# Three rounded passes in place of one full-precision product: the first graph layer of a fused graph network

## The chip, the cores and the metric

The kernel runs on one core of one Trainium2 chip. The metric is the device time of one execution in microseconds (us); lower is better. TensorE (PE, with its weight loads as PEld) multiplies, VectorE (DVE), ScalarE (ACT) and GpSimd (POOL) do elementwise work, SyncE (SP) issues DMAs. DVE and ACT can read PE's results in PSUM; PSUM has eight banks here, each used as a tile of 128 x 512 float32.

## The reference, cut to what matters

The program is a chain of four graph networks on `x` (64 x 128 x 128), with residual sums and layer norms. The change touches the third network's first layer only. With `x` the normed result of the convolution before it:

```
h = relu(einsum('ts,bsh->bth', adj, x @ Wg0 + bg0))     # first layer
h = relu(einsum('ts,bsh->bth', adj, h @ Wg1 + bg1))     # second layer
for p in 1..4:  # an LSTM over windows of p steps, its last state replaces rows of h
    last = lstm_last(Wih[p-1], Whh[p-1], bih[p-1], bhh[p-1], windows(h, p))
```

The kernel uses `adj @ (x @ Wg0 + bg0) = (adj @ x) @ Wg0 + rowsum(adj) * bg0`: it mixes the rows first and multiplies by `Wg0` behind that. The last term is `B0`, made ahead.

## The kernel before, in words

Each engine has its own program, written out by hand as stages. The 64 graphs are cut into NT = 16 tiles of TB = 4 graphs, TC = 512 columns. `in_turns` writes turns u = 0, 1, 2, ...; in turn u each listed stage (delay d, stage) handles tile t = u - d, in the order of the list. The engines meet at semaphores only.

The parts of the program follow each other: weights and preparation, the first network (0 to about 100 us), the convolution network (to about 188 us), the two graph layers (186 to 247.5 us), the LSTM recurrence (to about 508 us), then scores, softmax and output layer. The graph layers are not apart from the convolution: their stages are appended with an offset of `LAYERS_AT = 18` turns, so turns 18 to 21 hold the tail of the convolution as well. On PE and POOL the convolution's stages come first in a turn, on ACT and DVE the layers' stages come first.

The stages of the layers, for tile t (delay in brackets):

- PE: `mix1` (0) multiplies four blocks of `XS` by `adjT` into `pAg`; `prod1` (1) multiplies `ag` by `Wg0s` into `pH1`; `prod2` (3) multiplies `h1` by `Wg1s` into `pG`; `mix2` (4) multiplies `gs` by `adjT` into `pH2`. In a turn the order is mix1, prod2, prod1, mix2.
- ACT: `c1` (1) copies `pAg` to `ag`; `r1` (2) is a relu on `h1`; `high` (5) writes the rounded relu of `pH2` to `T_hi`; `log_picked` (3, once) needs a table load.
- DVE: `a1` (1) adds `B0`; `a2` (3) adds the second bias; `low` (5) writes what the rounding in `high` left over to `T_lo`; `sum_picked` (2, once).

`prod1` is one product in full float32. The profile shows it as two matmul instructions of 128 x 512 and two weight loads (line L1040). The LSTM (L1257) and the convolution's row mixing (L924 to L926) already work with three rounded passes, high times high, high times low, low times high, on operands of type F32R.

The convolution's stages that share these turns: on DVE `shift1` (5: two reciprocals and one more small operation) and `stats1` (4: a sum `z`, then statistics); on ACT `apply1` (6: three activations of 128 x 128) and `root1` (5: a square root); on PE `product` (4) and `mix` (3).

Far ahead of all this, POOL splits two other matrices into rounded and remaining parts (L582, L583), within a block that ends for all engines at about 61 us; SP issues the loads of `W3s`, `Wg0s`, `Wg1s` and two biases (semaphore `w_in`) at tile 10 of the same block.

Of the kernel before, what the change touches and what calls it, by code (L numbers as in the profile page):

```python
# [5 lines left out]
ALU = mybir.AluOpType  # L6
ACT = mybir.ActivationFunctionType
AX = mybir.AxisListType
F32 = mybir.dt.float32
F32R = mybir.dt.float32r  # L10
I32 = mybir.dt.int32

P = 128
NB = 64
TB = 4
TC = TB * P
# [264 lines left out]
def adj_resnorm_kernel(nc, x, adj, W1, b1, g1, be1, W2, b2, g2, be2, W3, bias3, Wg0, bg0, Wg1, bg1,  # L281
# [5 lines left out]
    with Scope(nc) as top:  # L287
# [7 lines left out]
        WQV_hi, WQV_lo = sb("WQV_hi", [P, 2 * P], F32R), sb("WQV_lo", [P, 2 * P], F32R)  # L295
# [25 lines left out]
        zero_scope = Scope(nc)  # L321
        zero_scope.__enter__()
        high_scope = Scope(nc, "right")
        high_scope.__enter__()
        picked_rows = high_scope.sb("picked_rows", [P, EC, P])
        dst1h = high_scope.sb("dst1h", [P, EC, P])
        adjT = zero_scope.sb("adjT", [P, P])
        W3s = zero_scope.sb("W3s", [P, 3, P])
        bias3_all = zero_scope.sb("bias3_all", [P, P])
        Wg0s = zero_scope.sb("Wg0s", [P, P])  # L330
# [6 lines left out]
        splitT_hi = zero_scope.sb("splitT_hi", [P, 3, P], F32R)  # L337
        splitT_lo = zero_scope.sb("splitT_lo", [P, 3, P], F32R)
# [23 lines left out]
        splitT = hidden_scope.sb("splitT", [P, 3, P])  # L362
# [141 lines left out]
        with Scope(nc) as sc:  # L504
# [23 lines left out]
            with nc.Block() as block:  # L528
# [25 lines left out]
                @block.gpsimd  # L554
                def _(pool):
                    link = Chain(pool, pool_chain)
                    pool.iota(iota_i[:, :], pattern=[[1, NE]], base=0, channel_multiplier=0)
                    link(pool.iota(iota_ci[:, :], pattern=[[P, EC]], base=0, channel_multiplier=1))
                    pool.wait_ge(idx_in, 64)
                    pool.tensor_copy(iota_row[:, :], iota_i[:, :])  # L560
                    pool.tensor_copy(iota_col[:, :], iota_ci[:, :])
                    for i in range(2):
                        pool.tensor_copy(idx_row[:, i, :], idx_row_i[:, i, :])
                        link(pool.tensor_copy(idx_col[:, :, i], idx_col_i[:, i, :]))

                    pool.tensor_scalar(key_row[:, :], idx_row[:, 0, :], float(NE), None, ALU.mult)
                    link(pool.tensor_scalar(key_col[:, :], idx_col[:, :, 0], float(NE), None, ALU.mult))
                    pool.tensor_tensor(key_row[:, :], key_row[:, :], iota_row[:, :], ALU.add)
                    link(pool.tensor_tensor(key_col[:, :], key_col[:, :], iota_col[:, :], ALU.add))
                    for c in range(EC):  # L570
                        pool.tensor_scalar(lower[:, c, :], key_row[:, :], key_col[:, c:c + 1], None, ALU.is_lt).then_inc(lower_ok, 1)
                        for i in range(2):
                            link(pool.tensor_scalar(spread[:, i, c, :], ones[:, :], idx_col[:, c, i:i + 1], None, ALU.mult))
                    pool.wait_ge(rank_ok, 1)
                    for c in range(EC):
                        link(pool.tensor_scalar(perm[:, c, :], iota_row[:, :], rank[:, c:c + 1], None, ALU.is_equal))
                    pool.engine_nop().then_inc(perm_ok, 1)
                    pool.wait_ge(part_used, 1)

                    for whole, hi, lo in ((splitT[:, :, :], splitT_hi[:, :, :], splitT_lo[:, :, :]),  # L580
                                          (WQV[:, :], WQV_hi[:, :], WQV_lo[:, :])):
                        link(pool.tensor_copy(hi, whole))  # L582
                        pool.tensor_tensor(lo, whole, hi.bitcast(F32), ALU.subtract)  # L583

                @block.tensor
                def _(pe):
# [230 lines left out]
        with Scope(nc) as sc:  # L817
            yT = sc.sb("yT_c", [P, 2, TC])
            z0 = sc.sb("z0", [P, 2, TB, P])
            x1 = sc.sb("x1", [P, 2, TB, P])  # L820
            x1_hi = sc.sb("x1_hi", [P, 2, TB, P], F32R)
            x1_lo = sc.sb("x1_lo", [P, 2, TB, P], F32R)
            mixed = sc.sb("mixed", [P, 2, 3, TB, P])
            z1 = sc.sb("z1", [P, 2, TB, P])
            ag = sc.sb("ag", [P, 2, TC])
            h1 = sc.sb("h1", [P, 2, TB, P])
            gs = sc.sb("gs", [P, 2, TB, P])

        high_scope.__exit__(None, None, None)

        PLACES = 6
        with Scope(nc) as sc:
# [169 lines left out]
        def graph_layers():  # L1002
# [1 line left out]
            picked_ok, log_ok, pool_chain = (late_scope.sem(n) for n in ("picked_ok", "log_ok", "pool_chain_d"))  # L1004
            pAg, pH1, pG, pH2 = (BANK[0], BANK[2]), (BANK[3], BANK[4]), (BANK[5], BANK[6]), (BANK[1], BANK[7])
            lo_done = h_low_done
            a_done, ag_done, g0_done, h1p_done, h1_done, g1_done, gs_done, m2_done, hi_done = (
                late_scope.sem(n) for n in ("a_done", "ag_done", "g0_done", "h1p_done", "h1_done", "g1_done", "gs_done", "m2_done", "hi_done_d"))

            def in_time(bank):  # L1010
                return bank[:, :].rearrange("p (b t) -> p t b", b=TB)
# [11 lines left out]
            def on_pe(pe):  # L1023
                def mix1(t, s, j, at):

                    if t == 0:
                        pe.wait_ge(z0_done, NT)
                    pe.wait_ge(x2_done, BA * (t + 1))
                    pe.wait_ge(x2p_done, (TB - BA) * (t + 1))
                    if late(t):  # L1030
                        pe.wait_ge(ag_done, t - 1)
                    for b in range(TB):
                        ins = pe.matmul(pAg[s][:, P * b:P * b + P], XS[:, TB * t + b, :], adjT[:, :], start=True, stop=True)  # L1033
                    ins.then_inc(a_done, 1)

                def prod1(t, s, j, at):
                    pe.wait_ge(ag_done, t + 1)
                    if late(t):
                        pe.wait_ge(h1p_done, t - 1)
                    pe.matmul(pH1[s][:, :], Wg0s[:, :], ag[:, s, :], start=True, stop=True).then_inc(g0_done, 1)  # L1040

                def prod2(t, s, j, at):
                    if t == 0:
                        pe.wait_ge(z1_done, NT)
                    pe.wait_ge(h1_done, t + 1)
                    if late(t):
                        pe.wait_ge(gs_done, t - 1)
                    for b in range(TB):
                        ins = pe.matmul(pG[s][:, P * b:P * b + P], h1[:, s, b, :], Wg1s[:, :], start=True, stop=True)  # L1049
                    ins.then_inc(g1_done, 1)  # L1050

                def mix2(t, s, j, at):
                    if t == 0:
                        pe.wait_ge(n1.sh_done, NT)
                    pe.wait_ge(gs_done, t + 1)
                    if late(t):
                        pe.wait_ge(lo_done, t - 1)
                    for b in range(TB):
                        ins = pe.matmul(pH2[s][:, P * b:P * b + P], gs[:, s, b, :], adjT[:, :], start=True, stop=True)  # L1059
                    ins.then_inc(m2_done, 1)  # L1060
                return [(0, mix1), (3, prod2), (1, prod1), (4, mix2)]

            def on_act(act):
                def c1(t, s, j, at):
                    act.wait_ge(a_done, t + 1)
                    if late(t):
                        act.wait_ge(g0_done, t - 1)
                    act.copy(ag[:, s, :], pAg[s][:, :]).then_inc(ag_done, 1)

                def r1(t, s, j, at):  # L1070
                    act.wait_ge(h1p_done, t + 1)
                    act.activation(h1[:, s, :, :], h1[:, s, :, :], ACT.Relu).then_inc(h1_done, 1)

                def high(t, s, j, at):
                    act.wait_ge(m2_done, t + 1)
                    act.activation(tile_in(H_hi, at), in_time(pH2[s]), ACT.Relu).then_inc(hi_done, 1)

                def log_picked(t, s, j, at):
                    if t == 0:
                        act.wait_ge(picked_ok, 1)  # L1080
                        act.activation(logs[:, :], picked[:, :], ACT.Ln, bias=log_eps[:, 0:1]).then_inc(log_ok, 1)
                return [(1, c1), (5, high), (2, r1), (3, log_picked)]

            def on_dve(dve):
                def a1(t, s, j, at):
                    dve.wait_ge(g0_done, t + 1)
                    if late(t):
                        dve.wait_ge(g1_done, t - 1)
                    dve.tensor_tensor(h1[:, s, :, :], pH1[s][:, :].rearrange("p (b d) -> p b d", b=TB),
                                      B0[:, :].unsqueeze(1).broadcast_to([P, TB, P]), ALU.add).then_inc(h1p_done, 1)  # L1090
# [13 lines left out]
                def sum_picked(t, s, j, at):  # L1104
                    if t == 0:
                        dve.wait_ge(dst_chain, EC)
                        dve.tensor_reduce(picked[:, :], dst1h[:, :, :], AX.X, ALU.add).then_inc(picked_ok, 1)
                return [(5, low), (3, a2), (1, a1), (2, sum_picked)]

            return on_pool, on_pe, on_act, on_dve  # L1110

# [589 lines left out]
```

## Time and profile before

| what | value |
|---|---|
| median of 3 runs | 672.73 us (672.26 to 676.31) |
| the profiled execution's own time | 672.57 us |
| its span | 670.6 us |
| PE, DVE, ACT, POOL busy over the span | 92%, 76%, 69%, 37% |
| mean granted TensorE clock | 0.968 of full speed |

Busy time is the share in which an engine had an instruction in work; records of matmuls overlap, since they are pipelined, so for PE the distance from one start to the next tells the cost. The span leaves out about 2 us that the device time has around it.

### The profile page before, as it was taken

To read this page: it belongs to the slowest core of one execution; us is meant where nothing else is said; L and a number is where in the kernel's file an instruction comes from. 1 tells how busy PE (TensorE), PEld (TensorE's weight loads), DVE (VectorE), ACT (ScalarE), POOL (GpSimd) and SP (SyncE) were. 2 spreads that over 40 slices of the span, in tenths; PEclk is the share of its full clock that TensorE was granted. 3 is DMA by queue.
4 is the path that set the end of the run, shared out by engine and by line. 5 is a ranking of instruction groups with operands and counts; after the bars stand their busy time and mean duration, and the time that the engine had idled before them with its cause. 6 is when DMAs were issued, how large, how long until landed. Compare 5 with 4: busy or idle time off the path is not lost.

```text
span 670.6 us, 11703 instructions
## 1 busy us (share of the span) xinstructions
PE 614.9 (92%) x3790; PEld 523.7 (78%) x3790; DVE 506.7 (76%) x1360; ACT 463.8 (69%) x861; POOL 246.8 (37%) x319
## 2 busy tenths in 40 slices
PE   6997968999999998989989999999996999899994
PEld 5874437999978886767768999987774888779893
DVE  4875876888755557878788888887777888659895
ACT  3875855889864458777877777766553789665666
POOL 4023307998910004344343333333435667300000
PEclk9998997999999998989999999999997999899998
DMA  5441001211000000000000000000000000001222
GB/s 154 146 139 31 0 14 50 61 51 48 2 1 1 1 1 1 0 0 0 0 1 1 1 0 1 1 0 1 1 0 1 2 7 4 12 6 41 64 79 79
DMA packets 32782, 16.90 MB, mean 25 GB/s; under 512 B 1964, under 2 KB 32728, under 8 KB 32728
## 3 DMA queue, kind: packets, MB, share of 16 engines
q1 hardware_dynamic: 31672, 15.69, 8.0%
q8 instruction: 29, 0.48, 0.3%
q10 hardware_dynamic: 1056, 0.52, 0.3%
q14 instruction: 25, 0.20, 0.1%
HBM read 11.76 MB, written 4.46 MB: 24 GB/s over the span
## 4 chain that ended last, share of the span: by engine, by line
PE 65%; DVE 10%; ACT 5%; issue 3%; POOL 2%; DMA 0%; DVEq 0%; ACTq 0%; SPq 0%; POOLq 0%
PE banks L1257 28%; PE banks L934 6%; PE banks L1540 4%; PE banks L1422 2%; DVE G L1293 2%; PE banks L1059 2%; PE banks L1411 2%; PE banks L1040 2%; PE banks L924 2%; PE banks L925 2%; PE banks L1049 2%; PE banks L1033 2%; PE banks L1528 2%; PE banks L926 2%; PE banks L1553 2%
## 5 line engine op out<-in xcount | busy, mean ns | idle before, releaser
L1267 ACT ACTIVATE G<-banks,lstm_b 128x512 f32<-128x512 f32 (+1 forms) x252 | 155.6, 636 | 63.7 <-PE banks L1257 53.3
L1257 PE MATMUL banks<-T_hi,WT_hi 128*128 128x512 f32 (+2 forms) x252 | 95.9, 380 | 11.5 <-POOL T_lo L1233 10.1
L1233 POOL TENSOR_TENSOR T_lo<-G,T_hi 128x512 f32 (+2 forms) x36 | 49.1, 1363 | 137.7 <-DVE T_hi L1296 137.7
L1257 PE MATMUL banks<-T_lo,WT_hi 128*128 128x512 f32 (+2 forms) x252 | 95.0, 377 | 0.0
L1257 PE MATMUL banks<-T_hi,WT_lo 128*128 128x512 f32 (+2 forms) x252 | 94.8, 376 | 0.0
L1236 POOL TENSOR_TENSOR S_lo<-G,S_hi 128x512 fp32r<-128x512 f32 (+1 forms) x36 | 45.5, 1264 | 78.2 <-DVE S_hi L1298 78.2
L1257 PEld LDWEIGHTS banks<-T_hi,WT_hi 128*128 128x128 f32 x252 | 48.1, 191 | 21.8 <-issue 9.0
L1293 DVE TENSOR_TENSOR G<-G 128x512 f32<-128x512 f32 (+1 forms) x72 | 45.1, 626 | 18.2 <-ACT G L1273 17.4
L143 DVE BATCH_NORM_STATS2 n_st<-z 128x6 f32<-128x128 f32 x256 | 55.8, 281 | 2.2
L1257 PEld LDWEIGHTS banks<-T_hi,WT_lo 128*128 128x128 f32 x252 | 48.2, 191 | 8.6
L1257 PEld LDWEIGHTS banks<-T_lo,WT_hi 128*128 128x128 f32 x252 | 48.1, 191 | 7.6
L1257 PE MATMUL banks<-S_hi,WT_hi 128*128 128x512 f32 (+1 forms) x144 | 52.0, 361 | 0.0
L1257 PE MATMUL banks<-S_hi,WT_lo 128*128 128x512 f32 (+1 forms) x144 | 51.9, 360 | 0.0
L1257 PE MATMUL banks<-S_lo,WT_hi 128*128 128x512 f32 (+1 forms) x144 | 51.7, 359 | 0.0
L1313 DVE TENSOR_TENSOR S_c<-G 128x512 f32<-128x512 f32 (+1 forms) x36 | 47.2, 1310 | 3.8
L1273 ACT ACTIVATE G<-S_c 128x512 f32<-128x512 f32 (+1 forms) x72 | 41.6, 577 | 9.4 <-DVE S_c L1313 9.0
L934 PE MATMUL banks<-W3s,mixed 128*128 128x128 f32 x384 | 45.5, 275 | 0.0
L1306 DVE TENSOR_TENSOR G<-G,S_c 128x512 f32<-128x512 f32 (+1 forms) x36 | 36.3, 1007 | 10.7 <-ACT G L1267 9.4
L934 PEld LDWEIGHTS banks<-W3s,mixed 128*128 128x128 f32 x384 | 44.3, 192 | 0.0
L958 ACT COPY mixed<-banks 128x384 f32<-128x384 f32 x64 | 30.7, 480 | 15.1 <-PE banks L926 13.2
L1316 DVE TENSOR_TENSOR S_c<-G 128x512 f32<-128x512 f32 (+1 forms) x36 | 27.2, 756 | 18.1 <-ACT G L1267 18.0
L1362 POOL TENSOR_SCALAR XS<-z,n_rs,n_sh 128x128 f32<-128x128 f32 x64 | 27.8, 449 | 28.2 <-DVE n_sh L165 28.1
(231 smaller groups left out, 1567.7 us busy)
## 6 DMA issues: line engine op xcount, KB each, us to landing
xs_c<-in_x_dram SPq DMA_DIRECT2D x16, 256.0 KB, 2.7
out_dram<-os_ SPq DMA_DIRECT2D x16, 256.0 KB, 2.3
xs_a<-in_x_dram SPq DMA_DIRECT2D x14, 256.0 KB, 3.0
Wn<-in_L_gnn_Wih_dram SPq DMA_DIRECT2D x4, 256.0 KB, 2.9
score_rows<-sT SPq DMA_DIRECT2D x64, 4.0 KB
Wn<-in_L_gnn_Whh_dram SPq DMA_DIRECT2D x3, 256.0 KB, 2.8
xs_a<-in_x_dram ACTq DMA_DIRECT2D x2, 256.0 KB, 3.6
eT<-score_rows SPq DMA_DIRECT2D x2, 128.0 KB, 2.0
```

The costliest lines, as they stand in the source:

```text
L143: dve.bn_stats(self.st[:, s, b, :], z[:, b, :]).then_inc(self.stats_done, 1)
L934: ins = pe.matmul(pO[s][:, P * b:P * b + P], mixed[:, s, k, b, :], W3s[:, k, :], start=(k == 0), stop=(k == 2))
L958: act.copy(mixed[:, s, :, b, :], pMx[b][:, 0:3 * P].rearrange("p (k i) -> p k i", k=3)).then_inc(mixed_done, 1)
L1233: pool.tensor_tensor(ts.windows(H_lo), h.rearrange("p (w b) -> p w b", b=GB), ts.windows(H_hi).bitcast(F32), ALU.subtract).then_inc(lo_don ...
L1236: pool.tensor_tensor(cols(S_lo[:, ts.place, :], ts), h, cols(S_hi[:, ts.place, :], ts).bitcast(F32), ALU.subtract).then_inc(lo_done, 1)
L1257: ins = pe.matmul(cols(pG[ts.slot][g], ts), w, h, start=(i == 0), stop=(i == len(parts) - 1))
L1267: act.activation(cols(G[:, ts.slot, g, :], ts), cols(pG[ts.slot][g], ts), ACT.Tanh if g == G_ else ACT.Sigmoid, bias=lstm_b[:, 4 * ts.pi + ...
L1273: act.activation(cols(G[:, ts.slot, G_, :], ts), cols(S_c[:, ts.place, :], ts), ACT.Tanh).then_inc(tanh_done, 1)
L1293: dve.tensor_tensor(h, cols(G[:, ts.slot, O, :], ts), cols(G[:, ts.slot, G_, :], ts), ALU.mult).then_inc(h_done, 1)
L1306: dve.tensor_tensor(f_, f_, cell, ALU.mult).then_inc(fc_done, 1)
L1313: dve.tensor_tensor(cell, f_, i_, ALU.add).then_inc(cell_done, 1)
L1362: pool.tensor_scalar(XS[:, TB * t + b, :], z2[:, s, b, :], n2.rs[:, s, b:b + 1], n2.sh[:, s, b:b + 1], ALU.mult, ALU.add).then_inc(x3_done, 1)
```

## The change

The rounded high part of the mixed rows is written by ACT (`c1` writes `ag_hi` instead of `ag`), the rest by a new DVE stage `agg_low`, first in DVE's turn. `prod1` becomes three F32R matmuls. POOL splits `Wg0s` once, at the end of its part of the early block, with a wait for the weights' five loads. Every stage from `prod1` on comes one turn later, so the layers take 22 turns and not 21. `mix1` and `prod1` wait for `agl_done` (the DVE stage) instead of `ag_done` (the ACT copy). The buffers `ag_hi`, `ag_lo`, `h1` and `gs` move to memory that the right-hand scope gave up.

```diff
+        Wg0_hi, Wg0_lo = zero_scope.sb("Wg0_hi", [P, P], F32R), zero_scope.sb("Wg0_lo", [P, P], F32R)
...
+                    def halves_of(whole, hi, lo):
                         link(pool.tensor_copy(hi, whole))
                         pool.tensor_tensor(lo, whole, hi.bitcast(F32), ALU.subtract)
+                    halves_of(splitT[:, :, :], splitT_hi[:, :, :], splitT_lo[:, :, :])
+                    halves_of(WQV[:, :], WQV_hi[:, :], WQV_lo[:, :])
+                    pool.wait_ge(w_in, 80)
+                    halves_of(Wg0s[:, :], Wg0_hi[:, :], Wg0_lo[:, :])
...
-            ag = sc.sb("ag", [P, 2, TC])
...
+            ag_hi = sc.sb("ag_hi", [P, 2, TC], F32R)
+            ag_lo = sc.sb("ag_lo", [P, 2, TC], F32R)
...
                     if late(t):
-                        pe.wait_ge(ag_done, t - 1)
+                        pe.wait_ge(agl_done, t - 1)
...
                 def prod1(t, s, j, at):
-                    pe.wait_ge(ag_done, t + 1)
+                    pe.wait_ge(agl_done, t + 1)
                     if late(t):
                         pe.wait_ge(h1p_done, t - 1)
-                    pe.matmul(pH1[s][:, :], Wg0s[:, :], ag[:, s, :], start=True, stop=True).then_inc(g0_done, 1)
+                    pe.matmul(pH1[s][:, :], Wg0_hi[:, :], ag_hi[:, s, :], start=True, stop=False)
+                    pe.matmul(pH1[s][:, :], Wg0_lo[:, :], ag_hi[:, s, :], start=False, stop=False)
+                    pe.matmul(pH1[s][:, :], Wg0_hi[:, :], ag_lo[:, s, :], start=False, stop=True).then_inc(g0_done, 1)
...
-                return [(0, mix1), (3, prod2), (1, prod1), (4, mix2)]
+                return [(0, mix1), (4, prod2), (2, prod1), (5, mix2)]
...
-                    act.copy(ag[:, s, :], pAg[s][:, :]).then_inc(ag_done, 1)
+                    act.copy(ag_hi[:, s, :], pAg[s][:, :]).then_inc(ag_done, 1)
...
-                return [(1, c1), (5, high), (2, r1), (3, log_picked)]
+                return [(1, c1), (6, high), (3, r1), (3, log_picked)]
...
+                def agg_low(t, s, j, at):
+                    dve.wait_ge(ag_done, t + 1)
+                    dve.tensor_tensor(ag_lo[:, s, :], pAg[s][:, :], ag_hi[:, s, :].bitcast(F32), ALU.subtract).then_inc(agl_done, 1)
...
-                return [(5, low), (3, a2), (1, a1), (2, sum_picked)]
+                return [(1, agg_low), (6, low), (4, a2), (2, a1), (2, sum_picked)]
```

The first place where the order differs is PE from turn 19 on (`XS` rows are mix1, `Wg0s` rows prod1, `Wg1s` rows prod2, `gs` rows mix2, `W3s` rows the convolution's last product). Before:

```order
L934 MATMUL banks<-W3s,mixed 128x128 x12
L1033 MATMUL banks<-adjT,XS 128x128 x4
L1040 MATMUL banks<-ag,Wg0s 128x512
L1033 MATMUL banks<-adjT,XS 128x128 x4
L1040 MATMUL banks<-ag,Wg0s 128x512
L1033 MATMUL banks<-adjT,XS 128x128 x4
L1049 MATMUL banks<-Wg1s,h 128x128 x4
L1040 MATMUL banks<-ag,Wg0s 128x512
```

And with the change:

```order
L943 MATMUL banks<-W3s,mixed 128x128 x12
L1042 MATMUL banks<-adjT,XS 128x128 x8
L1049 MATMUL banks<-ag_hi,Wg_hi 128x512
L1050 MATMUL banks<-ag_hi,Wg_lo 128x512
L1051 MATMUL banks<-ag_lo,Wg_hi 128x512
L1042 MATMUL banks<-adjT,XS 128x128 x4
L1049 MATMUL banks<-ag_hi,Wg_hi 128x512
L1050 MATMUL banks<-ag_hi,Wg_lo 128x512
L1051 MATMUL banks<-ag_lo,Wg_hi 128x512
L1042 MATMUL banks<-adjT,XS 128x128 x4
L1060 MATMUL banks<-Wg1s,h 128x128 x4
```

Two tiles are mixed in a row before the first product, each product is three rows, and the second layer begins one turn later.

The second place is DVE in turns 19 and 20 (`n_sd` and `n_sh` rows are shift1, `z` to `n_mv` stats1). Before:

```order
L1089 TENSOR_TENSOR h<-banks,B 128x512
L161 RECIPROCAL n_rs<-n_sd 128x4
L163 RECIPROCAL banks<-n_sd 128x4
L165 SCALAR_TENSOR_TENSOR n_sh<-n_mv,banks 128x4
L990 TENSOR_TENSOR z<-banks,XS 128x512
L143 BN_STATS n_st<-z 128x6 x4
L146 MEMSET n_spare 128x1
L148 BN_AGGR n_mv<-n_st 128x2 x4
L1089 TENSOR_TENSOR h<-banks,B 128x512
L1107 TENSOR_REDUCE picked<-dst1h 128x2
```

And with the change:

```order
L1098 TENSOR_TENSOR ag_lo<-banks,ag_hi 128x512
L161 RECIPROCAL n_rs<-n_sd 128x4
L163 RECIPROCAL banks<-n_sd 128x4
L165 SCALAR_TENSOR_TENSOR n_sh<-n_mv,banks 128x4
L999 TENSOR_TENSOR z<-banks,XS 128x512
L143 BN_STATS n_st<-z 128x6 x4
L146 MEMSET n_spare 128x1
L148 BN_AGGR n_mv<-n_st 128x2 x4
L1098 TENSOR_TENSOR ag_lo<-banks,ag_hi 128x512
L1104 TENSOR_TENSOR h<-banks,B 128x512
L1122 TENSOR_REDUCE picked<-dst1h 128x2
```

The convolution's last statistics stand behind the subtraction for tile 0 and no longer behind the first product; the subtraction for tile 1 stands behind those statistics.

## Rows read from the trace of the kernel before

**Rows 1.** The chain of waits, one full turn of the layers: start us, us, what.

```profile
207.40 0.89 PE banks L1059 x8
208.29 0.89 PE banks L1033 x8
209.18 0.89 PE banks L1049 x8
210.07 0.86 PE banks L1040 x2
210.93 0.89 PE banks L1059 x8
```

**Rows 2.** Timeline of DVE, one full turn: start us, us, engine line op [idle before].

```profile
208.95 0.69 DVE L1101 SCALAR_TENSOR_TENSOR T_lo<-banks,T_hi 128x512 fp32r<-128x512 f32 x1 [0.83 <-ACT T_hi L1076]
210.11 0.69 DVE L1096 TENSOR_TENSOR gs<-banks,bg_all 128x512 f32<-128x512 f32 x1 [0.47 <-PE banks L1049]
210.97 0.69 DVE L1089 TENSOR_TENSOR h<-banks,B 128x512 f32<-128x512 f32 x1 [0.17 <-PE banks L1040]
```

**Rows 3.** Timeline of PE, rounded passes of the LSTM, the first and the last of seven starts in a row.

```profile
248.04 0.39 PE L1257 MATMUL banks<-T_hi,WT_lo 128*128 128x512 f32 x1
...
249.44 0.40 PE L1257 MATMUL banks<-T_hi,WT_lo 128*128 128x512 f32 x1
```

**Rows 4.** Timeline of PE, turns 19 to 23, and the end of the layers.

```profile
189.54 1.06 PE L1033 MATMUL banks<-adjT,XS 128*128 128x128 f32 x8
...
195.43 1.12 PE L1040 MATMUL banks<-ag,Wg0s 128*128 128x512 f32 x2 [0.44 <-ACT ag L1068]
...
199.19 1.12 PE L1040 MATMUL banks<-ag,Wg0s 128*128 128x512 f32 x2 [0.85 <-ACT ag L1068]
...
246.57 1.16 PE L1059 MATMUL banks<-adjT,gs 128*128 128x128 f32 x8 [0.22 <-DVE gs L1096]
247.49 0.48 PE L1257 MATMUL banks<-T_hi,WT_hi 128*128 128x512 f32 x1
```

**Rows 5.** Timeline of DVE and ACT, the turns that hold the convolution's tail.

```profile
191.50 0.69 DVE L1089 TENSOR_TENSOR h<-banks,B 128x512 f32<-128x512 f32 x1 [5.26 <-PE banks L1040]
192.56 0.69 DVE L990 TENSOR_TENSOR z<-banks,XS 128x512 f32<-128x512 f32 x1
194.29 0.28 DVE L148 BATCH_NORM_AGGREGATE n_mv<-n_st 128x2 f32<-128x6 f32 x3
195.06 0.41 DVE L1107 TENSOR_REDUCE picked<-dst1h 128x2 f32<-128x256 f32 x1
...
188.71 0.28 ACT L153 ACTIVATE n_sd<-n_mv,eps 128x4 f32<-128x4 f32 x1
190.64 0.59 ACT L1068 COPY ag<-banks 128x512 f32<-128x512 f32 x1 [1.64 <-PE banks L1033]
195.93 1.28 ACT L1081 ACT_TABLE_LOAD   x1
197.42 1.25 ACT L966 ACTIVATE XS<-z,n_sh,n_rs 128x128 f32<-128x128 f32 x3
```

**Rows 6.** Timeline of POOL and SP in the early block.

```profile
40.40 0.72 POOL L583 TENSOR_TENSOR WQV_lo<-WQV,WQV_hi 128x256 fp32r<-128x256 f32 x1
61.10 1.83 POOL L766 TENSOR_SCALAR less<-srow,scol 128x256 f32<-128x256 f32 x2 [19.97 <-POOLq L528]
...
35.50 0.44 SPq L545 DMA_DIRECT2D bg_all<-in_L_gnn_bg_dram  x1
```

**Rows 7.** Busy time by stretch: us, PE, PEld, DVE, ACT, POOL busy, then clock.

```profile
290.00:292.00 2.00, 0.25 (x2) 0.20 (x2) 0.90 (x2) 2.00 (x5) 1.54 (x1) 1.00 0.00 0
292.00:296.00 4.00, 4.00 (x12) 3.06 (x12) 2.53 (x5) 3.20 (x6) 1.27 (x1) 0.60 0.00 0
343.00:346.00 3.00, 0.34 (x1) 0.30 (x2) 2.27 (x4) 2.37 (x5) 2.13 (x2) 1.00 0.02 5
346.00:349.00 3.00, 3.00 (x16) 2.58 (x15) 1.88 (x4) 2.44 (x5) 1.29 (x1) 1.00 0.00 0
```

More of the change, by code:

```diff
@@ L578, in _ @@
                     pool.wait_ge(part_used, 1)
-                    for whole, hi, lo in ((splitT[:, :, :], splitT_hi[:, :, :], splitT_lo[:, :, :]),
-                                          (WQV[:, :], WQV_hi[:, :], WQV_lo[:, :])):
+                    def halves_of(whole, hi, lo):
                         link(pool.tensor_copy(hi, whole))
                         pool.tensor_tensor(lo, whole, hi.bitcast(F32), ALU.subtract)
+                    halves_of(splitT[:, :, :], splitT_hi[:, :, :], splitT_lo[:, :, :])
+                    halves_of(WQV[:, :], WQV_hi[:, :], WQV_lo[:, :])
+                    pool.wait_ge(w_in, 80)
+                    halves_of(Wg0s[:, :], Wg0_hi[:, :], Wg0_lo[:, :])
                 @block.tensor
@@ L824, in adj_resnorm_kernel @@
             z1 = sc.sb("z1", [P, 2, TB, P])
-            ag = sc.sb("ag", [P, 2, TC])
+            after_c = nc.sbuf_base
+        high_scope.__exit__(None, None, None)
+        with Scope(nc) as sc:
+            sc.sb("under_ag", [P, (after_c - nc.sbuf_base) // 4])
+            ag_hi = sc.sb("ag_hi", [P, 2, TC], F32R)
+            ag_lo = sc.sb("ag_lo", [P, 2, TC], F32R)
             h1 = sc.sb("h1", [P, 2, TB, P])
             gs = sc.sb("gs", [P, 2, TB, P])
-        high_scope.__exit__(None, None, None)
         PLACES = 6
@@ L1006, in graph_layers @@
             lo_done = h_low_done
-            a_done, ag_done, g0_done, h1p_done, h1_done, g1_done, gs_done, m2_done, hi_done = (
-                late_scope.sem(n) for n in ("a_done", "ag_done", "g0_done", "h1p_done", "h1_done", "g1_done", "gs_done", "m2_done", "hi_done_d"))
+            a_done, ag_done, agl_done, g0_done, h1p_done, h1_done, g1_done, gs_done, m2_done, hi_done = (
+                late_scope.sem(n) for n in ("a_done", "ag_done", "agl_done", "g0_done", "h1p_done", "h1_done", "g1_done", "gs_done", "m2_done", "hi_done_d"))
             def in_time(bank):
```

## The prediction

> **What bounds the kernel now.** I read the chain of waits first, over the stretch of the graph layers. From about 201 to 244 us it never leaves PE: mix1, prod2, prod1, mix2, and again, with nothing between [rows 1]. A full turn goes from 207.40 to 210.93 us, 3.53 us, of which the three products in blocks of 128 columns take 0.89 each and prod1 takes 0.86. The timeline of DVE shows an engine that waits three times in that turn, 0.83 us for ACT's rounding, 0.47 and 0.17 us for PE, and has an operation of 0.69 us behind each wait [rows 2]. So in a full turn PE decides, and only what PE issues counts. Around the full turns it is otherwise: the timeline of PE has prod1 waiting for ACT's copy in turns 21 and 23 [rows 4], where the tail of the convolution shares DVE and ACT with the layers, and the last mix2 waits 0.22 us for DVE.
>
> **PE: three passes for one product.** Removed per tile: the full-precision product, 0.86 us. Added: three rounded passes of 512 columns. The same form, with new weights for each pass, runs in the LSTM: seven starts from 248.04 to 249.44 us at full clock, 1.40 / 6 = 0.233 us each [rows 3]. Three cost 0.70 us. That is 0.16 us less per tile and 16 x 0.16 = 2.56 us less over the tiles, all of it on PE's own path in the full turns. The bounds: 0.21 us per pass if the passes run as fast as a quarter of the 0.86 us (0.645 for three, 3.4 us gained in all), and 0.27 us per pass if the first of three also pays, in every tile, the 0.1 us by which a product behind a wait is longer (1.16 against 1.06 in [rows 4]): 0.80 for three, 1.0 us gained. I take 0.233, because it comes from the same instruction with its weight loads.
>
> A rule that gives another size: the Trainium skill, "FP8 and Floating Point Precision", TensorE Precision Notes, says that true FP32 is four passes through the array and a reduced one is one; "TensorE: Matmul & The Clock Gate", in "Wait — 56ns, not 53.3ns?", gives a start-to-start of N / 2.4 GHz plus about 2.5 ns, 215.7 ns at 512 columns. An estimate by these pages is three passes in 0.647 us and 3.4 us gained. The removed product agrees (0.86 is four times 0.215), the rounded rows do not (0.233), so the rows decide.
>
> **DVE: one more operation per tile.** agg_low reads PSUM and SBUF and writes 128 x 512, as `low` does: 0.69 us [rows 2], 16 times, 11 us of DVE. It stands first in DVE's turn. Its input, ag_hi, was copied early (mix1 is the first product of the turn before), so it can run in the 0.83 us in which DVE now waits for `high`. `high` follows mix2, the last product of the turn before, and doesn't move against PE's turn. With a turn of 3 x 0.89 + 0.70 = 3.37 us from mix1 to mix1, counted from its start: agg_low 0 to 0.69, `low` 0.83 to 1.52, a2 behind prod2 at about 2.0 to 2.7, a1 behind prod1 (ends 2.49, visible 0.2 later) 2.7 to 3.4. So DVE is just done when the next turn begins, and the next agg_low may slip by a few hundredths without touching `low`. Nobody waits for it in a hurry: agg_low ends 2.7 us ahead of the next mix1 that needs its bank, and its product is two thirds of a turn further. Cost in full turns: nothing, with about 0.1 us of cover.
>
> **ACT.** Same number of copies, in F32R: `high` writes that type in about the time that c1 takes now. Nothing.
>
> **The extra turn.** It adds no PE work. At the end the last turns hold two products each and then one; the same a2 stands ahead of the last mix2, so the 0.22 us wait [rows 4] stays.
>
> **The turns with the convolution's tail.** Before, DVE reaches shift1 and stats1 of the last tiles only behind a1 of tile 0, for which it waits 5.26 us until 191.50 [rows 5]. Now agg_low stands there, and its copy is early. So: root1 ends at 188.99, shift1 (0.43) at about 189.45, stats1 starts when the product is visible (189.54, where mix1 of tile 1 starts [rows 4], + 0.2) and takes the 2.01 us from 192.56 to 194.57 [rows 5]: done at 191.75, 2.8 us earlier. But PE gets new waits, on agg_low in place of the copy, and each is DVE's or ACT's queue:
> - mix1 of tile 3 needs agg_low of tile 1, behind stats1: 191.75 + 0.69 = 192.44. PE is there at 189.54 + 0.89 + 0.89 + 0.70 = 192.02. Wait 0.45.
> - mix1 of tile 4 needs agg_low of tile 2. ACT's copy of tile 1 ends at about 191.2 [rows 5], then apply1 (1.25), root1 (0.29) and the copy (0.59): 193.3; DVE has a1 (0.69), sum_picked (0.41) and shift1 ahead and starts at about 194.0, done 194.7. PE is there at 194.1. Wait 0.6.
> - mix1 of tile 5 needs agg_low of tile 3. ACT: relu (0.6), table load and logarithm (1.5), apply1 (1.25), copy (0.59): 197.2; subtraction done at 197.95. PE is there at 197.15. Wait 0.8.
>
> Together 1.85 us. Before, the two waits of prod1 cost PE 0.44 and 0.85 us [rows 4] and 0.1 us each for a product behind a wait, 1.5 us. Net 0.3 us worse. As a check on the whole: mix2 of tile 0 would start at 197.95 + 2 x 0.89 + 0.70 = 200.43 and end at 201.32. Left are 39 products of 0.89 and 12 prod1 of 0.70, 43.1 us, and 0.4 us for the waits near the end (0.22 in the row, 0.1 for the product behind it): the LSTM's first product at 244.8, against 247.49 [rows 4], 2.7 us earlier.
>
> **POOL and the loads.** POOL adds a cast and a subtraction of 128 x 128, each under the 0.72 us of the 128 x 256 one [rows 6], at 41.1 us; the fifth load is issued at 35.50 and needs some 5 us. POOL waits 20 us there for the block's end. Without that cover it would cost 1.2 us. Nothing.
>
> **Behind the layers** nothing changes, so all of it moves forward by the gain.
>
> **The sum.** -2.56 (passes) + 0.3 (waits in the tail) = -2.3; the count of what is left gives -2.7, as it starts from the end of the waits and rounds otherwise. I take the middle, -2.5: 672.57 - 2.5 = **670.1 us**. The profiled execution is 0.16 below the median of the runs, so a median may as well be 670.2.
>
> **The rivals.**
> - *The tail costs more (chance 0.17).* The three waits are estimates through two queues each. If each is 0.5 us longer, 1.5 us are gone: 671.6. For it: ACT and DVE are the ones that PE waits for there already. Against: stats1 comes 2.8 us earlier.
> - *The passes are as fast as a quarter of the full product (0.08).* 3.4 gained, less 0.3: 669.5. This is the size that the Trainium skill's two pages named above give.
> - *The clock falls elsewhere.* PE's idle 1.75 us of 290 to 292 is followed by a stretch of 4 us at a granted 0.60 (1.2 GHz for most of it), but the longer idle of 343 to 346 us by none [rows 7]. So a shift of 2.5 us may remove such a stretch or add one. One is worth 4 x (1 - 0.60) = 1.6 us of PE's work. One less: 668.5 (0.08). One more: 671.7 (0.08). Two more: 673.3, slower than before; it decides from two on, since one does not eat the 2.5 us (0.03).
> - *DVE becomes the bound, slower (0.06).* If agg_low does not fit the 0.83 us wait but is added to the turn, DVE's turn is 3.53 + 0.70 = 4.2 us in place of PE's 3.37, in the 11 full turns: 11 x 0.7 = 7.7 us more than before, 680 us. Its place is DVE's queue between a1 of one turn and `low` of the next. It decides as soon as DVE's four operations with their waits pass 3.53 us. My timing above gives 3.4. For it: only 0.1 us of cover. Against: waits for PE shrink when DVE is late, and four times 0.69 is only 2.8 us.
> - *The change buys nothing (0.03).* The passes wait for one another's weights so that three take 0.86: 672.8.
>
> **How the numbers follow.** The forecast has 0.47; with the tail, one stretch of clock and the faster passes that is 0.88. The forecast's own range is 669.3 to 670.9. From 668.3 to 672.8 lie the forecast, the costlier tail, the faster passes and one stretch of clock either way; left out are two stretches, the DVE bound and small remainders. About 1% (6.7 us) is what a measurement of this kernel can tell from no change. Only the DVE bound passes it on the slow side, and no case but an unknown one on the fast side: faster 0.02, same 0.93, slower 0.05.
>
> **What would show it.** In the profile of the changed kernel: the chain of waits with a turn of 3.37 us and 0.70 for the three passes; DVE without the 0.83 us wait, agg_low in it; PE with three waits before mix1 between 192 and 198 us; the LSTM's first product at about 245. Wrong would be: a turn over 3.45 us, a wait of PE for DVE in the full turns, or the LSTM's part longer or shorter than before by a clock stretch.

## The result, and the profile after

The changed kernel takes 667.74 us in the median of 11 runs (666.75 to 670.66), the kernel before beside it on the same chip 672.33 us (11 runs). The ratio is 0.9932, 95% interval 0.9912 to 0.9952. That is faster by 0.7%, within the 1% of the class that was given 0.93, but below the forecast range (668.3 to 672.8) by 0.56 us. The profiled execution took 666.75 us with a span of 664.8 us, at a mean granted clock of 0.970. The page's first part has PE as busy as before, and DVE with 2 points more, for the new operation:

```profile
PE 609.6 (92%) x3806; PEld 523.8 (79%) x3806; DVE 516.3 (78%) x1376; ACT 464.9 (70%) x861; POOL 247.9 (37%) x321
```

The chain of waits of the kernel after, one full turn (start us, us, what), answers to [rows 1]:

```profile
208.33 0.89 PE banks L1070 x8
209.22 0.89 PE banks L1042 x8
210.11 0.89 PE banks L1060 x8
211.00 0.23 PE banks L1049
211.24 0.23 PE banks L1050
211.47 0.23 PE banks L1051
211.70 0.33 PE banks L1070 x3
```

The turn is 211.70 - 208.33 = 3.37 us, and the three passes take 0.70 of it, where one product took 0.86. DVE in a full turn (timeline; idle before and its releaser in brackets) answers to [rows 2]:

```profile
205.66 0.69 DVE L1098 TENSOR_TENSOR ag_lo<-banks,ag_hi 128x512 fp32r<-128x512 f32 x1
206.51 0.69 DVE L1116 SCALAR_TENSOR_TENSOR T_lo<-banks,T_hi 128x512 fp32r<-128x512 f32 x1 [0.16 <-ACT T_hi L1087]
207.67 0.69 DVE L1111 TENSOR_TENSOR gs<-banks,bg_all 128x512 f32<-128x512 f32 x1 [0.47 <-PE banks L1060]
208.36 0.69 DVE L1104 TENSOR_TENSOR h<-banks,B 128x512 f32<-128x512 f32 x1
209.03 0.69 DVE L1098 TENSOR_TENSOR ag_lo<-banks,ag_hi 128x512 fp32r<-128x512 f32 x1
```

The wait of 0.83 us has become the subtraction and 0.16 us of wait. The timeline of PE, turns 18 to 23 and the end of the layers, answers to [rows 4]:

```profile
183.76 1.05 PE L1042 MATMUL banks<-adjT,XS 128*128 128x128 f32 x8
...
189.59 0.40 PE L1051 MATMUL banks<-ag_lo,Wg_hi 128*128 128x512 f32 x1
190.27 1.13 PE L1042 MATMUL banks<-adjT,XS 128*128 128x128 f32 x8 [0.29 <-ACT XS L975]
...
191.70 0.40 PE L1051 MATMUL banks<-ag_lo,Wg_hi 128*128 128x512 f32 x1
192.14 1.13 PE L1042 MATMUL banks<-adjT,XS 128*128 128x128 f32 x8
...
194.47 0.40 PE L1051 MATMUL banks<-ag_lo,Wg_hi 128*128 128x512 f32 x1
195.49 1.13 PE L1042 MATMUL banks<-adjT,XS 128*128 128x128 f32 x8 [0.63 <-DVE ag_lo L1098]
...
241.59 1.16 PE L1070 MATMUL banks<-adjT,gs 128*128 128x128 f32 x8 [0.22 <-DVE gs L1111]
242.50 0.48 PE L1272 MATMUL banks<-T_hi,WT_hi 128*128 128x512 f32 x1
```

From the first mix1 to the LSTM's first product it is 242.50 - 183.76 = **58.74 us**. Before, these starts were 185.97 and 247.49: **61.52 us**. So the layers gained 2.78 us. I call this length "the layers" below, and read it in every trace. Two more parts of this first pair of profiles differ. Everything ahead of the first mix1 is 2.21 us shorter; e2_upstream below tests whether the edit does that. And the LSTM recurrence is 0.75 us shorter (259.22 against 259.97 us).

ACT and DVE in the same turns, which answer to [rows 5]:

```profile
191.41 1.28 ACT L1092 ACT_TABLE_LOAD   x1
192.70 0.29 ACT L1092 ACTIVATE logs<-picked,log_eps 128x2 f32<-128x2 f32 x1
192.90 1.25 ACT L975 ACTIVATE XS<-z,n_sh,n_rs 128x128 f32<-128x128 f32 x3
194.06 0.56 ACT L1079 CAST ag_hi<-banks 128x512 fp32r<-128x512 f32 x1
...
194.65 0.69 DVE L1098 TENSOR_TENSOR ag_lo<-banks,ag_hi 128x512 fp32r<-128x512 f32 x1 [1.82 <-ACT ag_hi L1079]
```

This is the chain behind the last of the three waits of PE: table load, apply1, rounding copy, subtraction, mix1 at 195.49.

### The profile page after: what moved, and what is told of

Read it like the earlier page. It is cut to its first block, busy times and chain, and to the rows that moved or that the text cites. A ratio compares the mean times of both kernels' runs of the same rounds, so it can differ in the third digit from the quotient of the medians.

```text
span 664.8 us, 11753 instructions
## 1 busy us (share of the span) xinstructions
PE 609.6 (92%) x3806; PEld 523.8 (79%) x3806; DVE 516.3 (78%) x1376; ACT 464.9 (70%) x861; POOL 247.9 (37%) x321
## 4 chain that ended last, share of the span: by engine, by line
PE 65%; DVE 9%; ACT 6%; issue 3%; POOL 2%; DMA 0%; DVEq 0%; SPq 0%; ACTq 0%; POOLq 0%
PE banks L1272 28%; PE banks L943 6%; PE banks L1555 4%; PE banks L1437 2%; PE banks L1070 2%; DVE G L1308 2%; PE banks L1426 2%; PE banks L1060 2%; PE banks L933 2%; PE banks L1042 2%; PE banks L934 2%; PE banks L1543 2%; PE banks L935 2%; PE banks L1568 2%; PE banks L1411 2%
## 5 line engine op out<-in xcount | busy, mean ns | idle before, releaser
L1251 POOL TENSOR_TENSOR S_lo<-G,S_hi 128x512 fp32r<-128x512 f32 (+1 forms) x36 | 45.5, 1265 | 77.0 <-DVE S_hi L1313 77.0
L1308 DVE TENSOR_TENSOR G<-G 128x512 f32<-128x512 f32 (+1 forms) x72 | 45.1, 626 | 18.5 <-ACT G L1288 17.7
L943 PE MATMUL banks<-W3s,mixed 128*128 128x128 f32 x384 | 45.5, 275 | 0.0
```

What stands on the lines that cost most here:

```text
L943: ins = pe.matmul(pO[s][:, P * b:P * b + P], mixed[:, s, k, b, :], W3s[:, k, :], start=(k == 0), stop=(k == 2))
L1251: pool.tensor_tensor(cols(S_lo[:, ts.place, :], ts), h, cols(S_hi[:, ts.place, :], ts).bitcast(F32), ALU.subtract).then_inc(lo_done, 1)
L1308: dve.tensor_tensor(h, cols(G[:, ts.slot, O, :], ts), cols(G[:, ts.slot, G_, :], ts), ALU.mult).then_inc(h_done, 1)
```

## The experiments

Four jobs ran, the first with the changed kernel alone; each job has its own runs of the kernel before. Single executions of one kernel scatter by 1.5 to 6 us, more than most effects here, so the table gives for each kernel the mean of its executions less the mean of before in the same job, with the standard error. "Rest" is that difference less what the layers' length explains (layers - 61.52). "Low clock" is the mean time per execution at the lower of TensorE's two levels (1.2 GHz against 2.4), worked out from each execution's span and mean granted clock as 2 x (1 - clock) x span. For before it is 46.0 +- 0.2 us (71 executions).

| kernel | runs | ratio, 95% interval | mean less before, us | layers, us | rest, us | low clock, us |
|---|---|---|---|---|---|---|
| the change, first job | 11 | 0.9932 [0.9912, 0.9952] | -4.3 +- 0.6 | 58.74 | -1.5 | 42.3 +- 0.8 |
| e1_again | 6 | 0.9944 [0.9922, 0.9966] | -3.8 +- 0.3 | 58.74 | -1.0 | 44.5 +- 1.1 |
| g3_again | 6 | 0.9931 [0.9906, 0.9955] | -3.9 +- 0.6 | 58.73 | -1.1 | 41.8 +- 1.2 |
| e2_upstream | 12 | 1.0004 [0.9991, 1.0017] | +0.2 +- 0.3 | 61.51 | +0.2 | 45.6 +- 0.7 |
| e3_fullprod | 12 | 0.9989 [0.9973, 1.0005] | -0.7 +- 0.4 | 61.02 | -0.2 | 45.4 +- 0.5 |
| e4_olddelay | 12 | 0.9998 [0.9981, 1.0015] | +0.2 +- 0.5 | 61.59 | +0.2 | 48.0 +- 0.7 |
| f1_twopass | 4 | 0.9872 [0.9843, 0.9902] | -8.2 +- 0.8 | 55.70 | -2.4 | 41.1 +- 1.7 |
| f2_fourpass | 12 | 1.0001 [0.9982, 1.0019] | +0.2 +- 0.5 | 61.89 | -0.2 | 46.9 +- 1.0 |
| f3_latelog | 7 | 0.9937 [0.9915, 0.9959] | -3.9 +- 0.7 | 57.86 | -0.2 | 45.4 +- 0.7 |
| f4_moredve | 10 | 0.9943 [0.9922, 0.9963] | -4.2 +- 0.6 | 59.28 | -1.9 | 40.7 +- 1.1 |
| g1_delay6 | 8 | 0.9955 [0.9935, 0.9976] | -2.6 +- 0.5 | 60.11 | -1.2 | 42.8 +- 0.8 |
| g2_delay12 | 12 | 0.9997 [0.9979, 1.0015] | -0.1 +- 0.5 | 61.48 | -0.1 | 45.5 +- 0.6 |
| g4_latelog | 6 | 0.9933 [0.9911, 0.9955] | -4.3 +- 0.5 | 57.88 | -0.7 | 45.1 +- 0.7 |

### Is it the layers, or what lies ahead of them?

e1_again is the changed kernel with no edit.

> The changed kernel once more, unaltered. Theory A (all of the gain is in the graph layers, the rest of the first difference was the luck of the executions): median 2.5 to 3.0 us below the kernel before, and the stretch from the first mix1 to the LSTM's first product again 58.7 us against 61.5. Theory B (something of the change also speeds up what runs ahead of the layers): median 4 to 5 us below, and the first mix1 again at about 183.8 us against 186.0. Theory C (a shorter run of the layers takes away a stretch of low clock at the LSTM's start): 3.3 to 3.6 us below, with full clock in the first 20 us of the LSTM.

e2_upstream is the change with the layers' own code as before: POOL's split, its wait and the moved buffers stay. Of its edit, PE's product and DVE's list:

```diff
-                    pe.matmul(pH1[s][:, :], Wg0_hi[:, :], ag_hi[:, s, :], start=True, stop=False)
-                    pe.matmul(pH1[s][:, :], Wg0_lo[:, :], ag_hi[:, s, :], start=False, stop=False)
-                    pe.matmul(pH1[s][:, :], Wg0_hi[:, :], ag_lo[:, s, :], start=False, stop=True).then_inc(g0_done, 1)
+                    pe.matmul(pH1[s][:, :], Wg0s[:, :], ag_hi[:, s, :], start=True, stop=True).then_inc(g0_done, 1)
...
-                return [(1, agg_low), (6, low), (4, a2), (2, a1), (2, sum_picked)]
+                return [(5, low), (3, a2), (1, a1), (2, sum_picked)]
```

> Only what the change does ahead of the layers and to memory: POOL's split of Wg0s, the new buffers and their places; the layers keep the full-precision product and the old delays, without the new DVE stage. Theory A: within 0.5 us of the kernel before, layers 61.5 us, first mix1 at 186. Theory B: 1.5 to 2 us below the kernel before, first mix1 at about 184. Theory C: as A.

The change repeats, at 3.8 us and with layers of 58.74 us. That lies between the sizes of theories A and B; C named 3.3 to 3.6 us and full clock in the LSTM's first 20 us, and the trace has 3.4 us at the low level there. What the change does ahead of the layers is alone worth nothing (+0.2 +- 0.3 us), which rules out B. The 2.21 us of the first pair are chance: two profiles of one kernel differ by more. Timeline of PE, the start of the first network's last part, in the first profile of the changed kernel and then in that of g3_again:

```profile
60.33 4.64 PE L757 MATMUL pOut_b<-hr,W2T 128*128 128x512 f32 x5 [4.84 <-ACT hr L742]
```

```profile
63.09 1.22 PE L757 MATMUL pOut_b<-hr,W2T 128*128 128x512 f32 x1 [4.84 <-ACT hr L742]
```

The same program reaches the same product 2.76 us apart. So all of the effect needs the change in the layers.

### The later turn, the passes, each alone

e3_fullprod keeps the new stage order and the subtraction, but has the full product on an unrounded copy; its subtraction gives zeros. e4_olddelay has the three passes with the stages' delays of before, on ACT and DVE as on PE. Of each edit the lines on PE are shown.

```diff
-                    pe.matmul(pH1[s][:, :], Wg0_hi[:, :], ag_hi[:, s, :], start=True, stop=False)
-                    pe.matmul(pH1[s][:, :], Wg0_lo[:, :], ag_hi[:, s, :], start=False, stop=False)
-                    pe.matmul(pH1[s][:, :], Wg0_hi[:, :], ag_lo[:, s, :], start=False, stop=True).then_inc(g0_done, 1)
+                    pe.matmul(pH1[s][:, :], Wg0s[:, :], ag_hi[:, s, :], start=True, stop=True).then_inc(g0_done, 1)
```

> All of the change, its delays and its DVE subtraction included, but the product is one full-precision one on an unrounded copy. Theory A: the full turn is 3.53 us again and 16 x 0.16 = 2.6 us come back, layers 61.3 us; 0 to 0.3 us below the kernel before. Theory B: layers 61.3 us too, but the median 1.5 to 2 us below the kernel before. Theory D (the later turn itself brings something in the turns that hold the convolution's tail): layers at 60.8 us or less.

```diff
-                return [(0, mix1), (4, prod2), (2, prod1), (5, mix2)]
+                return [(0, mix1), (3, prod2), (1, prod1), (4, mix2)]
```

> Three rounded passes and the subtraction, but with the old delays: prod1 in the turn behind mix1. In full turns nothing changes, 3.37 us. In the turns with the convolution's tail DVE again waits for the first product before it takes the last statistics, and the subtraction of tile 1 stands behind those: I expect PE to wait 2 to 3 us there, layers 61 us, the whole 2 to 2.5 us above the changed kernel. If the later turn is without worth, layers 58.7 us and no difference.

Neither alone can be told from before by its time, and the layers are 61.02 and 61.59 us against 61.52. The trace of e4_olddelay shows why. Timeline of PE, prod1 of three tiles:

```profile
190.69 1.05 PE L1042 MATMUL banks<-adjT,XS 128*128 128x128 f32 x8
194.59 0.50 PE L1049 MATMUL banks<-ag_hi,Wg_hi 128*128 128x512 f32 x1 [2.85 <-DVE ag_lo L1098]
...
197.62 0.50 PE L1049 MATMUL banks<-ag_hi,Wg_hi 128*128 128x512 f32 x1 [0.28 <-DVE ag_lo L1098]
...
200.96 0.50 PE L1049 MATMUL banks<-ag_hi,Wg_hi 128*128 128x512 f32 x1 [0.60 <-DVE ag_lo L1098]
```

With the old delays prod1 has to wait for the subtraction itself, 2.85 us once, and these waits eat the 2.56 us that the passes save. e4_olddelay stood 4.0 us above e1_again, where 2 to 2.5 us was expected: 2.85 of that is the layers. With the later turn and the full product the layers are 0.50 us shorter than before; the passes on top bring 61.02 - 58.74 = 2.28 us. (The 0.50 lies between what theories A and D had expected.)

### The price of a pass

f1_twopass drops the pass with `Wg0_lo` (less exact), f2_fourpass adds `Wg0_lo` times `ag_lo`.

```diff
-                    pe.matmul(pH1[s][:, :], Wg0_lo[:, :], ag_hi[:, s, :], start=False, stop=False)
```

> The changed kernel without the second pass (rounded rows times the rest of Wg0), so that the product is less exact. If each pass is PE's time and nothing else sets the turn: the full turn falls from 3.37 to 3.14 us and the layers from 58.7 to about 55.2 us (15 or 16 times 0.233). If DVE or the copies set it once PE is shorter: less than 2 us of the 3.7 arrive.

```diff
+                    pe.matmul(pH1[s][:, :], Wg0_lo[:, :], ag_lo[:, s, :], start=False, stop=False)
```

> The changed kernel with a fourth pass (rest times rest). One pass is 0.233 us: full turn 3.60 us, layers 62.4 us, so the LSTM starts later than in the kernel before although all else is as in the change. Theory C (the part of the gain above 2.8 us is less time at low clock, which depends on where in time PE's idle stretches fall): the time with the low-clock part taken off (span minus half of the time at low clock, mean over the runs) is 3.7 above the changed kernel's, 648.8 us, whatever the low-clock part does. Theory B (something else of the change is faster, too): about 647.5 or less.

Two starts of mix1 in a row, timeline of PE, of f1_twopass and then of f2_fourpass:

```profile
208.25 1.06 PE L1042 MATMUL banks<-adjT,XS 128*128 128x128 f32 x8
...
211.39 1.06 PE L1042 MATMUL banks<-adjT,XS 128*128 128x128 f32 x8
```

```profile
206.98 1.06 PE L1042 MATMUL banks<-adjT,XS 128*128 128x128 f32 x8
...
210.58 1.06 PE L1042 MATMUL banks<-adjT,XS 128*128 128x128 f32 x8
```

The turns are 3.14 and 3.60 us about the change's 3.37, so a pass costs 0.23 us in a full turn. Over the layers it is 3.04 and 3.15 us for 16 tiles, 0.19 to 0.20 per tile, because in the first turns PE waits anyway. With four passes nothing of the gain is left.

### Is DVE near its bound?

f4_moredve adds one more DVE operation of 128 x 512 per tile, behind the subtraction, whose result nobody uses.

```diff
+                    dve.bn_stats(spare[:, s, :], ag_hi[:, s, :].bitcast(F32))
```

> The changed kernel with one more DVE operation of 128 x 512 (statistics of the rounded rows, used by nobody) behind each subtraction. If DVE is near its bound as the prediction said (0.1 us of cover): the turn grows from 3.37 to about 3.9 us or more and the layers to 66 us. If DVE's waits of 0.16 and 0.47 us and the overlap of operations without a wait between them (0.60 us from start to start) are slack: turn 3.37 to 3.45 us, layers 58.7 to 60.5 us.

The turn stays at 3.37 us. Timeline of DVE in f4_moredve, a full turn:

```profile
207.52 0.69 DVE L1099 TENSOR_TENSOR ag_lo<-banks,ag_hi 128x512 fp32r<-128x512 f32 x1
208.13 0.68 DVE L1100 BATCH_NORM_STATS2 spare_st<-ag_hi 128x6 f32<-128x512 f32 x1
208.73 0.67 DVE L1118 SCALAR_TENSOR_TENSOR T_lo<-banks,T_hi 128x512 fp32r<-128x512 f32 x1
209.52 0.69 DVE L1113 TENSOR_TENSOR gs<-banks,bg_all 128x512 f32<-128x512 f32 x1
210.22 0.69 DVE L1106 TENSOR_TENSOR h<-banks,B 128x512 f32<-128x512 f32 x1
210.89 0.69 DVE L1099 TENSOR_TENSOR ag_lo<-banks,ag_hi 128x512 fp32r<-128x512 f32 x1
```

Five operations fit the turn. No wait is left, but mix1 is on time: operations behind one another start 0.60 to 0.70 us apart although each shows 0.69. So in the change DVE had about one operation of room, not 0.1 us. The layers did get 0.54 us longer, outside the full turns: PE is ready for mix1 of tile 4 at 193.20 us and starts it at 194.01, a wait of 0.81 us for DVE where the change has 0.21.

### The table load in the turns where PE waits

f3_latelog, and again in the last job g4_latelog, puts the once-only logarithm five turns later.

```diff
-                return [(1, c1), (6, high), (3, r1), (3, log_picked)]
+                return [(1, c1), (6, high), (3, r1), (8, log_picked)]
```

> The changed kernel with the table load and the logarithm five turns later, in the full turns, where ACT idles 1.4 us a turn. If the wait of mix1 of tile 5 (0.63 us plus the longer first product) comes from the table load ahead of the copy, it is gone: layers 57.9 to 58.1 us against 58.7, the LSTM 0.6 to 0.8 us earlier. If the queue of DVE is what holds it, no change. If the load does not fit the idle time of a full turn, 0.2 to 0.5 us are lost there.

> The changed kernel with the once-only logarithm of ACT five turns later, out of the turns in which PE waits for ACT and DVE. Seen once with layers of 57.9 us against 58.7. Theory A: 0.8 to 0.9 us under the changed kernel of this job. Theory C: anything from 1.5 us under it to level with it, as the time behind the layers then moves too.

Timeline of PE in f3_latelog: the mix1 that waited behind the table load follows the last pass with no wait (0.23 us from start to start).

```profile
199.89 0.39 PE L1051 MATMUL banks<-ag_lo,Wg_hi 128*128 128x512 f32 x1
200.12 1.05 PE L1042 MATMUL banks<-adjT,XS 128*128 128x128 f32 x8
```

The layers are 0.85 to 0.88 us shorter, twice. But the time is -3.9 +- 0.7 and -4.3 +- 0.5 us, where the change has -4.3, -3.8 and -3.9: no gain can be told, though one of 0.9 us would hardly stand out of this scatter. The low clock says where it may have gone: 45.3 +- 0.5 us, against 42.7 +- 0.6 over the change's 23 executions.

### Where the rest comes from

That left about 1.2 us by which the change gains more than its layers. Theory A takes what happens behind the layers as independent of when they end; theory C takes the place in time of PE's later idle stretches as what decides how long the low clock lasts. g1_delay6 and g2_delay12 put 6 and 12 useless rounded passes ahead of mix1 of tile 8, in the full turns, into a bank that mix1 then overwrites. g3_again is the changed kernel with no edit.

```diff
+                    if t == 8:
+                        for _ in range(12):
+                            pe.matmul(pAg[s][:, :], Wg0_hi[:, :], ag_hi[:, s, :], start=True, stop=True)
```

> The changed kernel with six more rounded passes (into a bank that mix1 then overwrites) ahead of mix1 of tile 8, in the middle of the full turns. PE bounds there, so the layers should take 6 x 0.233 = 1.4 us more, about 60.1 against 58.7 us, and everything behind them starts 1.4 us later. Theory A (plain adding: the time behind the layers does not depend on where it starts): 1.4 us over the changed kernel of this job. Theory C (the place of PE's idle stretches behind the layers decides how much time is spent at the low clock, and the earlier start is why the change gained over a microsecond more than its layers): more than 1.4 us, up to 2.8, with more low-clock time over the executions than the changed kernel has (about 43 us).

> The same with twelve passes: the layers take 2.8 us more, about 61.5 us, as long as in the kernel before, so the LSTM starts at the old place with the new product. Theory A: 2.8 us over the changed kernel of this job and 1.1 to 1.4 us under the kernel before. Theory C: level with the kernel before within 0.5 us (4.0 to 4.3 us over the changed kernel), with its low-clock time (about 46 us).

> The changed kernel, unaltered, beside its variants. Both theories: 4.0 to 4.4 us under the kernel before, ratio 0.9938, layers 58.7 us. It is here as the base from which the other three are counted.

The layers took 60.11 and 61.48 us, as computed. g2_delay12 costs 2.75 us in the layers and 3.8 +- 0.6 us in all: it stands level with before (-0.1 +- 0.5), where A wanted -1.1 to -1.4. Its low-clock time is back at 45.5 us. g1_delay6 costs 1.3 +- 0.7 us, as A has it and short of most of C's range, and its low-clock time is still the 42.8 us of the change. So neither of these two runs decides alone; the table does. Every kernel whose layers are 2.3 us or more longer than the change's (e2, e3, e4, f2, g2) has a rest within 0.2 us of zero, whatever was edited. The change and those up to 1.4 us longer (f4, g1) gain 1.0 to 1.9 us more than the layers give. Weighted by their errors the two groups have 0.0 +- 0.2 and -1.2 +- 0.2 us. With layers 0.9 us shorter (f3, g4) it is -0.5 +- 0.4, which could belong to either; 3.0 us shorter (f1) it is -2.4 +- 0.8 us.

That the rest is time at the low clock can be worked out, and f2_fourpass was run for it. Where PE is the bound, half speed costs an execution half of its low-clock time, so span less half of that time should follow the layers alone. For f2_fourpass it is 648.3 +- 0.3 us, where C had 648.8 (with layers 0.5 us longer than they came out) and the rival 647.5 or less. Against before in the same job, the twelve kernels that ran beside it stand by this measure within 0.9 us of what their layers give, with standard errors of 0.3 to 0.6: e1_again 3.1 us shorter for layers of 2.8, f1_twopass 5.7 for 5.8, g4_latelog 4.0 for 3.6, g2_delay12 -0.1 for 0.0; the furthest is e4_olddelay, 0.8 for -0.1.

The profiles, one of each kernel, show where it lies. Over the layers the granted clock is 1.00 in all fourteen. From the LSTM's first product to the end of the span it is 423.1 to 426.0 us in before and the five kernels with long layers (mean 424.6), and 422.3 to 424.1 in the three profiles of the change, f4 and g1 (mean 423.0).

In three of the traces the kind of event can be seen. The first long idle of PE in the LSTM (timeline), in before, the change and g2_delay12:

```profile
259.08 0.79 PE L1257 MATMUL banks<-T_hi,WT_hi 128*128 x1 [2.94 <-POOL T_lo L1233]
```

```profile
254.09 0.50 PE L1272 MATMUL banks<-T_hi,WT_hi 128*128 x1 [2.94 <-POOL T_lo L1248]
```

```profile
258.55 0.51 PE L1275 MATMUL banks<-T_hi,WT_hi 128*128 x1 [2.94 <-POOL T_lo L1251]
```

And the windows in which it ends and which follow it, in the same order (us, PE busy, granted clock):

```profile
256.00:260.00 4.00, 1.06 (x3) 0.83 0.00 0
260.00:264.00 4.00, 4.00 (x14) 0.74 0.02 4
```

```profile
252.00:256.00 4.00, 1.91 (x8) 1.00 0.01 4
256.00:260.00 4.00, 3.19 (x14) 1.00 0.00 0
```

```profile
256.00:260.00 4.00, 1.46 (x5) 0.92 0.02 4
260.00:264.00 4.00, 4.00 (x13) 0.65 0.00 0
```

The same idle of 2.94 us is followed by the low level in the first and third, by the high one in the second. The other low windows of these LSTMs, in the same order:

```profile
292.00:296.00 4.00, 4.00 (x12) 0.60 0.00 0
```

```profile
284.00:288.00 4.00, 2.25 (x8) 0.87 0.00 0
288.00:292.00 4.00, 4.00 (x14) 0.71 0.00 0
```

```profile
344.00:348.00 4.00, 3.53 (x9) 0.59 0.00 0
```

Summed over windows of 2 us, the LSTM spends 6.8 us at the low level in before, 3.4 in the change and 6.8 in g2_delay12; its length was 259.97, 259.22 and 260.79 us. The stretch 10 to 16 us behind the LSTM's start is there in the profiles of all six kernels with layers of 61.0 us or more, and missing in two of the change's three and in those of f4_moredve and f1_twopass. Why it goes stays open. It is not simply the moment at which the LSTM starts: with the scatter ahead of the layers, it started at 245.59 us in the profile of g3_again, which has no such stretch, and at 243.40 us in that of e1_again, which has one.

## Why the prediction was right and where it failed

**The passes: right.** Forecast 0.70 us for three and a turn of 3.37; both are in the trace, and f1 and f2 give 0.23 per pass. The 0.233 came from [rows 3]. The new rows have the same distance. An estimate from the Trainium skill ("TensorE: Matmul & The Clock Gate", in "Wait — 56ns, not 53.3ns?") was 0.216 us per pass; the trace does not agree, 0.233.

**The waits in the tail: the right places, one term misread.** PE is ready for the three mix1 at 189.82, 191.93 and 194.70 (the last pass's start and 0.233) and starts at 190.27, 192.14 and 195.49: 0.45, 0.21 and 0.79 us, where 0.45, 0.6 and 0.8 were forecast. For the first of them the profile names apply1, which ends at 190.17 us; the subtraction ends at 190.13, so the path that was forecast ends at nearly the same time. The second is shorter because the subtraction could start at 191.31 us, 0.5 us ahead of the forecast. The product behind the last two waits is 0.08 us longer, so that is some 1.6 us in place of 1.85. The step that was off is the 1.5 us taken for before. It used the idle in brackets, 0.44 and 0.85. The modelled end of a matmul overlaps the next start, so the bracket is short of the wait. From start to start, prod1 of before started 195.43 where PE was ready at 193.94 + 0.89 = 194.83, and 199.19 where it was ready at 198.18: 0.60 and 1.01, with 0.1 each 1.8 us. Net the tail is 0.2 us better, not 0.3 worse: -2.56 - 0.2 = -2.76, and -2.78 was measured. The count of what is left, which starts from times and not from idle, gave -2.7; the middle of the two, -2.5, gave away what it had. e3_fullprod's 0.50 us from the later turn alone is the same thing: its three waits come to 1.3 us against 1.8.

**DVE: right that it costs nothing in full turns, wrong on the cover.** The 0.1 us came from adding operations at 0.69 us each. Behind one another they start down to 0.60 us apart, and the rest of the waits, 0.16 and 0.47 us, is room too. The rival "DVE becomes the bound" did not come about even with one further operation (f4_moredve).

**ACT, POOL and the early block: right.** The cast to F32R takes 0.56 to 0.59 us, as the copy did; e2_upstream is at zero.

**"Behind the layers nothing changes, so all of it moves forward by the gain": wrong.** This step failed: it put at nothing a term that the runs show as 1.0 to 1.5 us. Over the three jobs that have it, the change gained 3.8 to 4.3 us in the mean, 2.8 of it in the layers and the rest behind them, with 1.5 to 4.2 us less at the low clock than before's 46.0. g2_delay12 and the four other kernels with long layers show that it hangs on how long the layers are, and not on what was edited; by what path is open. The prediction's own sign of being wrong, an LSTM shorter by a stretch of low clock, is in the first pair of profiles (3.4 us at the low level against 6.8). It stood among the rivals as "one less", 668.5 us, with a chance of 0.08 and as an accident of one execution; it came out as the mean of 23. The means of the three jobs, 668.2, 669.2 and 668.8, lie around that figure.

The median of the first job is under all of them. So of the 2.4 us by which 667.74 lies under 670.1, 0.3 is the layers and about 1.2 the clock behind them. The other 0.9 is scatter, for which the range had no term: the median lies 0.5 us under the mean of its own executions, the rest was 1.5 us in this job against 1.0 and 1.1 in the others, and the kernel before had a median of 672.33 in place of the 672.57 from which the prediction counted.

## What to carry to other kernels

Count a wait of PE from start to start against the time at which it could have started, not from the idle shown in front of it; the two differed by 0.16 us at each of two waits here. A stage that makes an operand for PE may want its own turn: here the passes were worth 2.3 us with it and nothing without. And where single traces show stretches of low clock behind PE's idle, a stage that gets 1 to 3 us shorter can change how many of them there are; here that was worth about 1 us. So a gain of that size is to be read from the length of the changed part, and a range for the whole needs such a term in both directions.

## What the runs showed of the hardware

- The time at the low clock is not a constant of the kernel. In 23 executions the change had 42.7 +- 0.6 us of it, before had 46.0 +- 0.2 in 71, and twelve useless passes (layers 2.8 us longer) brought it to 45.5 +- 0.6 (12). Half of that time taken off the span leaves what the layers give, within 0.9 us in twelve kernels.
- Shortening the layers by 0.85 to 0.88 us more (f3_latelog, g4_latelog) brought it from 42.7 to 45.3 +- 0.5, and no gain in time could be told.
- DVE operations of 128 x 512 that show 0.69 us start as little as 0.60 us apart.
- The same program reached the same product 2.76 us apart in two profiles (60.33 and 63.09 us), with the layers equal to 0.01 us.
- A rounded pass of 512 columns with new weights takes 0.233 us from start to start, the full product 0.86 us: three passes save 0.16 us a tile, four cost 0.07 us more than the product (turns of 3.37 and 3.60 us against 3.53).
